# A four-layer graph network on one core: the order of the first loads and of the row sums

### Which function is being tuned?

```python
deg = adj.sum(axis=1)                      # layer 0: row sums of the adjacency
dis = (deg + EPS) ** (-0.5)
a_norm = dis[:, None] * adj * dis[None, :]
h = a_norm @ x
x = layernorm(x + h @ W.T + b)
...                                        # layers 1 and 2: attention masked or biased by adj,
scores = (H @ W_Q) @ (H @ W_K).T * A * scale   # which the kernel computes with W_Q @ W_K.T
...                                        # layer 3: adjacency again, with degrees by count
```

### What does the change do?

The requests for the first two adjacency tiles and for the weights W0 and WQ1 move ahead of those for the rows of x. On VectorE sums 0 and 1 move ahead of the reductions over x, and sum 4 ahead of the turning of x; on ScalarE sums 0 and 1 move in between the results of the product M2, and sum 4 behind the last result of M1. Inside the turning of x there are now six sums (5 to 10) in the place of five (4 to 8), and eleven (11 to 21) follow it in the place of thirteen.

```diff
-SUMMED_AT = {3: 4, 7: 5, 11: 6, 15: 7, 19: 8}
+SUMMED_AT = {1: 5, 4: 6, 8: 7, 12: 8, 16: 9, 20: 10}
...
             load_weight(WK1, wk1)
             load_weight(WQ2, wq2)
             load_weight(WK2, wk2)
-            first = 0
-            for g, many in enumerate(X_FIRST):
-                sp.dma_start(x_group(g), x[first * P:(first + many) * P, :].rearrange("(t p) n -> p t n", p=P))\
-                    .then_inc(x_in[g], 16)
-                first += many
-            sp.dma_start(xr[:, 0, :], x[first * P:(first + 1) * P, :]).then_inc(x_in[len(X_FIRST)], 16)
-            sp.wait_ge(xr_zero, 1)
-            for p0 in TAIL_COPIES:
-                sp.dma_start(xr[p0:p0 + TAIL, 1, :], x[N - TAIL:N, :]).then_inc(x_in[len(X_FIRST) + 1], 16)
-            load_weight(W0, w0)
-            load_weight(WQ1, wq1)
...
             first_pass(0)
             first_pass(1)
+            load_weight(W0, w0)
+            load_weight(WQ1, wq1)
+            first = 0
+            for g, many in enumerate(X_FIRST):
+                sp.dma_start(x_group(g), x[first * P:(first + many) * P, :].rearrange("(t p) n -> p t n", p=P))\
+                    .then_inc(x_in[g], 16)
+                first += many
+            sp.dma_start(xr[:, 0, :], x[first * P:(first + 1) * P, :]).then_inc(x_in[len(X_FIRST)], 16)
+            sp.wait_ge(xr_zero, 1)
+            for p0 in TAIL_COPIES:
+                sp.dma_start(xr[p0:p0 + TAIL, 1, :], x[N - TAIL:N, :]).then_inc(x_in[len(X_FIRST) + 1], 16)
             load_weight(WV2, wv2)
...
             for o in range(KD):
                 take_job(slot3(M2_SLOT)[:, o, :], RSQRT_D)
+                if o in (1, 2):
+                    sum_abs(o - 1)
...
-            sum_abs(0)
             for o in range(KD):
                 take_job(slot3(WQ1T)[:, o, :], total=colsum[:, KD + o:KD + o + 1])
             for o in range(KD):
                 take_job(slot3(WV2T)[:, o, :])
-            sum_abs(1)
             for o in range(KD):
                 take_job(slot3(M1_SLOT)[:, o, :], RSQRT_D)
                 if o == 0:
                     act.wait_ge(scales_set, 1)
                     nc.scalar.activation(first_halves[:, 0, :], slot(W0T), ACT.Copy, scale=early_scale[:, 0:1]).then_inc(split_hi, 1)
-                elif o < 3:
+                else:
                     sum_abs(o + 1)
...
             centre(WK1T, 0, 4)
+            sum_row(0)
+            sum_row(1)
             first = 0
             for g, many in enumerate(X_FIRST):
                 dve.wait_ge(x_in[g], 16)
...
             nc.vector.tensor_reduce(early[:, 1:2], xabs[:, :], AX.X, ALU.max)
-            sum_row(0)
             dve.wait_ge(job_taken, 14)
             nc.vector.tensor_reduce(early[:, 0:1], slot(W0T), AX.X, ALU.max, apply_absolute_value=True).then_inc(early_set, 1)
-            sum_row(1)
             centre(WQ1T, KD, 18)
...
             sum_row(3)
+            sum_row(4)
```

### Where does the old version spend its time?

One profiled execution on the slowest core, in us unless ns is written; L12 is line 12 of the kernel. 1 busy time (PEld: TensorE's weight loads), 2 busy tenths in 40 slices (PEclk: granted clock), 3 DMA queues, 4 the chain that ended last, 5 costly groups with the idle time before them and its releaser, 6 DMA issues.

```text
span 2314.9 us, 33774 instructions
## 1 busy us (share of the span) xinstructions
PE 2263.3 (98%) x12815; PEld 1154.1 (50%) x12815; DVE 1419.9 (61%) x2670; ACT 560.8 (24%) x743; POOL 162.5 (7%) x292
## 2 busy tenths in 40 slices
PE   7989999999999999999999999999999999999997
PEld 4545555545555555554554555555555554444443
DVE  5885666554666766677675566666666667333333
ACT  3872333221222122221233222122221224100000
POOL 0001111110000000000000000000000000011111
PEclk9999999999999999999999999999999999999999
DMA  9747877860344444433453144444433446133342
GB/s 371 286 175 266 292 263 274 295 209 1 103 125 126 125 116 125 123 111 112 120 162 106 36 130 125 126 117 124 124 109 112 119 107 197 42 138 134 134 147 93
DMA packets 121453, 347.16 MB, mean 150 GB/s; under 512 B 22078, under 2 KB 55870, under 8 KB 103202
## 3 DMA queue, kind: packets, MB, share of 16 engines
q1 hardware_dynamic: 107026, 298.03, 40.1%
q0 software_dynamic: 14336, 47.89, 6.1%
HBM read 209.67 MB, written 78.49 MB: 124 GB/s over the span
## 4 chain that ended last, share of the span: by engine, by line
PE 86%; DVE 4%; SPq 3%; issue 3%; ACT 2%; DMA 2%; POOL 0%; DVEq 0%; ACTq 0%; POOLq 0%
PE bank L898 46%; PE bank L815 23%; PE bank L786 8%; PE bank L800 5%; PE bank L836 2%; SPq L520 2%; PE bank L852 1%; ACT junk L958 1%; DMA m<-in_L_gnn_Wv 1%; DVE cmax L1400 1%; PE bank L727 1%; ACT arow L1061 0%; DMA pT<-in_adj 0%; DVE pT L1340 0%; DVE deg L1191 0%
## 5 line engine op out<-in xcount | busy, mean ns | idle before, releaser
L898 PE MATMUL bank<-v,pT 128*128 128x512 f16 x5248 | 1163.3, 380 | 5.7 <-DMA pT<-turned_adjacency 2.7
L898 PEld LDWEIGHTS bank<-v,pT 128*128 128x128 f16 x5248 | 512.2, 98 | 592.8 <-issue 12.6
L815 PE MATMUL bank<-xT,qT 128*128 128x512 f16 (+1 forms) x3168 | 617.4, 354 | 0.5 <-DVE qT L1377 0.5
L815 PEld LDWEIGHTS bank<-xT,qT 128*128 128x128 f16 x3168 | 293.3, 98 | 312.2 <-DVE qT L1377 1.0
L1021 ACT ACTIVATE pT<-columns 128x1408 f16<-128x1408 f32 x80 | 110.2, 1377 | 561.2 <-DMA columns<-blocks 561.2
L786 PE MATMUL bank<-w,xT 128*128 128x512 f16 x1056 | 231.7, 379 | 2.5 <-ACT v L1004 1.7
L1061 ACT ACTIVATE arow<-arow,negmax,const 128x2708 f32<-128x2708 f32 x44 | 116.3, 2643 | 371.9 <-DVE negmax L1418 196.7
L1275 DVE STREAM_TRANSPOSE blocks<-arow 128x2688 f32<-128x2688 f32 x40 | 119.1, 2978 | 120.2 <-ACT arow L1061 120.2
L786 PEld LDWEIGHTS bank<-w,xT 128*128 128x128 f16 x1056 | 102.3, 98 | 128.3 <-issue 8.3
L1400 DVE TENSOR_REDUCE cmax<-arow 128x1 f32<-128x512 f32 (+1 forms) x264 | 158.9, 615 | 2.5
L1353 DVE SCALAR_TENSOR_TENSOR pT<-bank,ascale,pT 128x512 f16<-128x512 f32 x132 | 87.9, 679 | 96.2 <-ACT pT L1043 95.6
(11 more groups left out here) (188 smaller groups left out, 1325.0 us busy)
## 6 DMA issues: line engine op xcount, KB each, us to landing
arow<-in_adj SPq DMA_DIRECT2D x67, 1354.0 KB, 6.4
columns<-blocks SPq DMA_DIRECT2D x640, 88.0 KB, 2.1
turned_adjacency<-pT SPq DMA_DIRECT2D x22, 1376.0 KB, 6.2
pT<-turned_adjacency SPq DMA_DIRECT2D x22, 1376.0 KB, 5.8
x_rows<-xn POOLq DMA_DIRECT2D x66, 256.0 KB, 2.4
x_turned<-xt SPq DMA_DIRECT2D x264, 64.0 KB, 4.6
xr<-x_rows POOLq DMA_DIRECT2D x66, 256.0 KB, 3.1
blocks<-x_turned SPq DMA_DIRECT2D x46, 256.0 KB, 6.4
```

The lines of the kernel that those rows point to most:

```text
L815: last = nc.tensor.matmul(b[:, 0:w], qT[:, s, qh, k, :], xT[:, xh, k, 512 * c:512 * c + w], start=(n == 0), stop=(n == 3 * KD - 1))
L898: last = nc.tensor.matmul(out_bank[s][:, :], pT[:, s, ph * TILES + k, :], v16[:, k, vh, :], start=(k == 0 and ph + vh == 0), stop=(k == TI ...
```

### How long did it take before?

| | |
|---|---|
| time, median of 3 | 2317.12 us (2312.85 to 2317.84) |
| profiled execution: its own time, its span | 2316.43 us, 2314.9 us |
| TensorE busy over the span | 98% |
| opening, to the first matmul of layer 0's aggregation | 146.75 us |
| one row sum on VectorE; one absolute sum on ScalarE | 2.96 us; 2.45 us and 0.19 us to read it out |
| largest magnitude of the rows of x in `xr`, on VectorE | 1.21 us |
| an adjacency tile; a weight; x in groups of 5, 5 and 10 tiles; a tile of x; its tail, 3 copies | 1354 KB; 1024 KB; 1280, 1280 and 2560 KB; 256 KB; 40 KB each |

### Faster or slower?

The kernel needs nearly the same time, 0.37% more.

| | before | changed |
|---|---|---|
| time, median of 7 | 2314.92 us | 2323.79 us |
| lowest to highest | 2312.85 to 2317.84 us | 2322.27 to 2327.66 us |
| profiled execution: its own time, its span | 2316.43, 2314.9 us | 2323.79, 2322.2 us |
| first matmul of layer 0's aggregation | 146.75 us | 156.41 us |
| first matmul of layer 1's queries (L800) | 553.3 us | 560.6 us |

The ratio is 1.0037, with a 95% interval of 1.0026 to 1.0049. The opening is 9.66 us longer in the two profiled executions. Their times lie 7.4 us apart, the medians 8.9 us: 2.4 us come back inside layer 0 of these two executions, which nothing in the change explains.

What follows compares the result with a forecast made beforehand. The prediction took the opening, before layer 0 multiplies, to bound the kernel. Its terms, -5.8 + 3.5 + 1.7 + 0.6 = 0, gave 2317.5 us, no measurable change, between 2313 and 2322 us.

Steps and rivals of the forecast that it cites:

- each with its projection: Behind the turning of x: two sums leave the run, a projection going with each at 2.92 us, saving 5.8 us.
- the late x: Opening: x queues behind 4,756 KB more, so the product starts near 53.7 us instead of 50.22 us, 3.5 us late.
- sum 4: On ScalarE, ahead of the first conversion of x: this sum makes that conversion about 1.7 us late.
- the sixth sum: Inside the turning of x: six sums instead of five add 2.96 us, of which perhaps a fifth shows, 0.6 us.
- way to slower: Turning and loads: the added sum falls wholly on the chain, x lands 2 us later still; 2322 us, chance of slower 0.17.

### Why the prediction of no change was wrong

**The main cause.** The prediction took two sums, "each with its projection", out of the row of work behind the turning of x: 2 x 2.92 = 5.8 us saved. Only the sums left it; this is the step that failed. Seven tiles are projected during the turning of x and 15 remain behind it, before and after. In this kernel ScalarE empties one projection's bank of PSUM beside each sum, and TensorE can run only two banks ahead of it. With thirteen sums TensorE ended its projections at 138.5 us, before the largest degree factor, for which the aggregation waits, was known at 140.94 us. With eleven sums, three projections started only at 139.62 us, when ScalarE had emptied a bank behind the last sum but one, and ended at 149.06 us. The degree factor was ready at 144.08 us; TensorE came to it at 150.65 us. These 6.5 us and 3.15 us of later sums are the whole 9.66 us by which layer 0's aggregation starts later, and the reason for 2323.79 us against 2314.92 us. Emptying two more banks between the sums, with nothing else altered, moved the end of the projections from 149.06 to 142.6 us (1.1 us of this came from earlier in that execution) and lowered the time from 2323.79 to 2319.8 us, 1.0018 times the kernel before instead of 1.0037.

**What that row could have given at most.** Seven projections without a gap between them took 18.29 us, 2.61 us each, so fifteen need some 39.2 us of TensorE. In the kernel before the row took 41.9 us (96.62 to 138.5 us), and TensorE then waited 0.73 us for the degree factor. By this estimate, sums taken out of the row could bring the aggregation forward by some 3.4 us at most, and the prediction counted 5.8 us. In the changed kernel with two more banks emptied between the sums the row took 39.9 us (102.75 to 142.6 us): TensorE itself was then close to setting its length.

**What was right: the price of the late x.** The estimate put the landing of the third group of x at 42.6 us, the end of the centring at 53.6 us and the start of the product at 53.7 us. The trace has 42.86, 53.67 and 53.73 us. With the new order of loads and the old order of sums the kernel took 2320.08 us, 1.0022 times the kernel before. Its aggregation started 4.22 us late, against the 3.5 us priced. That is the second cause, and not a small one: with the loads put back and the sums left moved the kernel took 2316.85 us, 6.9 us less than the changed kernel, while the two banks gave back 4.0 us. But the late x stood in the forecast at nearly its price, and the projections stood there as a saving.

**How the parts add up, at the start of the aggregation.** The new loads alone moved it by 4.22 us, all of it through later sums (the degree factor was ready at 145.15 us). The new sums alone (2316.85 us, 1.0008 times the kernel before) moved it by 2.16 us: their last sum ended 3.15 us earlier, and TensorE, with its projections left behind, came to the degree factor 5.3 us after it was ready (143.15 against 137.8 us). With both, the new sums gain only 1.07 us, since ScalarE and VectorE wait 2.3 us for the last but one adjacency tile, which landed at 136.42 us, no earlier than with the new loads alone (135.92 us); and the projections cost 6.5 us. That is 4.22 - 1.07 + 6.5 = 9.65 us. The last but one tile was requested earlier (125.36 against 127.29 us) but took 11.06 us to land instead of 8.6 us. From 115 to 132.5 us the loads of the changed kernel moved 390 to 433 GB/s, where the new loads alone reach 442 GB/s at most between 90 and 140 us, so the loads themselves probably set this landing; no run tests it.

**What was nearly right: sum 4 and the sixth sum.** Sum 4 ahead of the first conversion of x was priced at 1.7 us; from the end of the product to the first projection the chain takes 4.48 us (69.44 to 73.92) against 2.94 us (64.41 to 67.35), 1.5 us more. The sixth sum inside the turning of x was put at 0.6 us; the stretch from the first projection to the row behind the turning took 29.92 us (73.92 to 103.84) against 29.27 us (67.35 to 96.62), 0.65 us more. That the number fits is luck: 1.7 us of it come from a slow first projection, and without them the stretch became 1.0 us shorter. With the sums moved and the old loads, where that projection ran at full clock, it took 28.23 us. Up to ScalarE's sum 11 the prediction's terms come to zero; it began at 107.59 us against 105.75 us, 1.84 us late.

**What was left out: TensorE's clock.** The product waits 3.18 us for the centring, and TensorE stands idle. The stretches around it, before and then after (window, length, busy time and instructions of TensorE, weight loads, VectorE, ScalarE, GpSimd, granted clock, DMA share, GB/s):

```profile
50.00:57.00 7.00, 7.00 (x18) 3.13 (x17) 3.90 (x6) 5.53 (x6) 0.74 (x1) 0.93 1.00 420
```

```profile
53.70:61.00 7.30, 7.28 (x13) 3.17 (x14) 3.70 (x6) 1.84 (x2) 0.00 (x0) 0.77 1.00 424
...
73.90:78.40 4.50, 4.48 (x14) 1.86 (x15) 4.16 (x3) 2.77 (x3) 0.00 (x0) 0.62 0.80 305
139.60:149.00 9.40, 9.38 (x37) 4.05 (x38) 3.49 (x6) 4.00 (x5) 2.26 (x3) 0.83 0.18 56
```

A granted clock of 1 is 2.4 GHz, and 0.5 is 1.2 GHz, so these stretches hold time at both levels. The product took 15.71 us instead of 14.16 us, the first projection 4.45 us instead of 2.76 us, and the three at the end 9.44 us instead of the 7.8 us that three take at full clock. Each followed an idle time of TensorE: 3.18, 2.28 and 2.59 us. That the idle time brought the lower clock is not shown; a gap of 2.28 us was followed by full clock in another kernel, as the last section tells. The first two come to 3.2 us by sum 11. The turning of x, otherwise 1.0 us shorter and not 0.6 us longer, made up half of that, which leaves the 1.84 us but for a few tenths.

**What the sums brought in the end.** With the loads in their old order, the moved sums ended 3.15 us earlier than before (136.0 against 139.15 us), not 5.8 - 1.7 - 0.6 = 3.5 us. That this is nearly the price is in part luck: ScalarE's sum 11 began 4.76 us earlier (100.99 against 105.75 us), and 1.6 us of it went into longer waits for the last two adjacency tiles. None of it reached the aggregation, since TensorE was then the later of the two engines that it waits for. The rival that the prediction named as its way to slower, a sixth sum wholly on the chain and x 2 us later still, did not occur: that group of x landed 0.3 us later than estimated, and the sixth sum did not lengthen the turning.

### What carries over to other kernels?

When a loop interleaves two kinds of work, moving one kind out of it leaves the other kind without cover: count the turns and what each turn hides, for every engine, before pricing a turn as saved. Here one sum and one projection shared 2.92 us, and of the projection's 2.6 us on TensorE nothing went away with the sum. The engine that keeps its work then sets the length, so add up that work first. One kernel was not run: the old loads, the moved sums and two more banks emptied between them. With the old loads and the moved sums that row began at 97.24 us and the degree factor was ready at 137.8 us; with 39.2 us of projections and 1.75 us for turning adjacency groups TensorE would come to it near 138.2 us if the sums ended as they did there, against 140.99 us in the kernel before. By this estimate that kernel would win some 2.8 us.

Where loads change places in one queue, the new landing can be estimated from the KB queued ahead of it and the landings of the kernel before: here the estimate by bytes was right to 0.3 us.

### What was unexpected in the hardware's numbers?

The clock behind a short idle time is not the same in each case. Ahead of the first projection TensorE was idle for 2.28 us in the changed kernel and in the one with two more projections beside sums; the granted clock over the projection was 0.62 in the one and 1.00 in the other, 4.45 and 2.76 us for the same twelve matmuls. In the kernel with the sums moved alone the gap was 2.27 us, and the clock stayed at 1.00. Gaps of 1.66 and 1.43 us in the kernel with the sums moved alone were followed by full clock (twelve matmuls in 2.75 us and 24 in 5.34 us). In this kernel such a gap is better priced with a range of 0 to 1.7 us than with one number. One execution of each kernel was profiled, so it is open whether the same kernel would show the same clock again.

The longer idle time ahead of layer 0's aggregation, 4.49 us in all five kernels, was followed by a lower clock every time, in the kernel before too: the first twelve matmuls took 4.30 to 5.05 us at a granted clock of 0.63 to 0.54, and the next twelve 2.75 us.
